# A routed block's first class of token tiles goes from 16 to 18 tiles, and both expert stages run 79 tiles instead of 80

## What was changed

The last block's first class holds token tiles 0 to 17 and the second 18 to 27; the third is as it was. The first class is now chosen in two pieces (tiles 0 to 15, then 16 and 17). Its two count results, 288 columns each, no longer fit one bank of 512 columns, so they go to two banks and are copied out by two instructions instead of one. Its count stands four turns later in TensorE's order. The rows of token tiles 16 and 17 share the four ring places of the first class, and the twelve other places are taken by token tiles 18 to 29. Both blocks run 79 expert tiles instead of 80 (`USED`); in the first block the eightieth tile of `grouped` is still stored, with the row numbers written by `number_out`. The number of scatters within attention's turns and `BEFORE_ROOT` are as they were.

```diff
@@ -27,7 +27,7 @@
...
-    CUT = (0, 16, 28, NT)
+    CUT = (0, 18, 28, NT)
@@ -36,7 +36,8 @@
...
-    DONE_1 = CUT[2] * TOPK + E
+    USED = NE_T - 1
+    DONE_1 = CUT[2] * TOPK + E - 1
@@ -60,7 +61,7 @@
...
-    COUNTED = CUT[1] // 2 + 4
+    COUNTED = CUT[1] // 2 + 3
@@ -240,7 +241,8 @@
...
-        row_places += [gathered_rows[:, r, :, :] for r in range(NT - len(row_places))]
+        FREE_AGAIN = len(row_places)
+        row_places += [gathered_rows[:, r, :, :] for r in range(NT - FREE_AGAIN)]
@@ -260,7 +262,7 @@
...
-                tb.copied = wd_flat[:, 8 * n:10 * n]
+                tb.copied = [wd_flat[:, (8 + k) * n:(9 + k) * n] for k in range(2)]
@@ -323,13 +325,17 @@
...
+        def last_in(r):
+
+            return CUT[1] - 1 - (CUT[1] - 1 - r) % RING
+
...
-            return 16 * (len(range(r, n, PLACES_Y)) + (NE_T // RING if r < RING else 0))
+            return 16 * (len(range(r, n, PLACES_Y)) + len(range(r, USED, RING)) * (r < RING))
@@ -361,7 +367,7 @@
...
-            return not isinstance(j, int) or 0 <= j < NE_T
+            return not isinstance(j, int) or 0 <= j < USED
@@ -377,14 +383,14 @@
...
-                   (-2, T, 7), (-2, T, 8), (-1, SCORE, 6), (-2, T, 9), (0, COUNT, 0), (-1, SCORE, 7), (-2, PV, 1),
-                   (-2, T, 10), (-2, T, 11), (-1, SCORE, 8), (-1, SCORE, 9), (-2, PV, 2), (0, V, 0), (-2, PV, 3),
+                   (-2, T, 7), (-2, T, 8), (-1, SCORE, 6), (-2, T, 9), (-1, SCORE, 7), (-2, PV, 1),
+                   (-2, T, 10), (-2, T, 11), (0, COUNT, 0), (-1, SCORE, 8), (-1, SCORE, 9), (-2, PV, 2), (0, V, 0), (-2, PV, 3),
...
-                    (10, T, 10), (12, CC, 0), (10, T, 11), (10, PV, 2), (12, MID_K, 0), (11, PRESET, 10), (11, PRESET, 11), (10, PV, 3), (12, V, 0), (13, NORM, 0), (12, V, 1),
+                    (10, T, 10), (10, T, 11), (12, CC, 0), (10, PV, 2), (12, MID_K, 0), (11, PRESET, 10), (11, PRESET, 11), (10, PV, 3), (12, V, 0), (13, NORM, 0), (12, V, 1),
@@ -563,12 +569,12 @@
...
-        def count_class(pe, a, dst):
+        def count_class(pe, a, before, total):
             pe.wait_ge(l["picks_ready"], a + 1)
-            n, ts = WIDE[a] * E, CLASS[a]
-            nc.tensor.matmul(dst[:, 0:n], tri[:, :], picks[:, ts, :].rearrange("p t e -> p (t e)"), start=True, stop=True)
-            nc.tensor.matmul(dst[:, n:2 * n].rearrange("p (e t) -> p e t", e=E), ones[:, :],
+            ts = CLASS[a]
+            nc.tensor.matmul(before, tri[:, :], picks[:, ts, :].rearrange("p t e -> p (t e)"), start=True, stop=True)
+            nc.tensor.matmul(total.rearrange("p (e t) -> p e t", e=E), ones[:, :],
                              picks[:, ts, :].rearrange("p t e -> p e t"), start=True, stop=True).then_inc(l["counts_done"], 1)
@@ -593,11 +599,11 @@
...
                         pe.wait_ge(at["left_ready"], 2 * (b + 1))
-                        count_class(pe, 0, bankA)
+                        count_class(pe, 0, *[b_[:, 0:WIDE[0] * E] for b_ in (bankB, bankA)])
                 elif kind == COUNT:
...
                         pe.wait_ge(l["gated"], 2 * B)
-                        count_class(pe, 1, bank[6])
+                        count_class(pe, 1, *[bank[6][:, k * WIDE[1] * E:(k + 1) * WIDE[1] * E] for k in range(2)])
                 elif kind == PASSED:
@@ -617,7 +623,7 @@
...
                     if b == COUNTED:
-                        pe.wait_ge(l["counts_ready"], 1)
+                        pe.wait_ge(l["counts_ready"], 2)
                     for u in range(2):
@@ -732,8 +738,9 @@
...
                 act.wait_ge(at["o_transposed"], 2 * B)
-            elif t >= CUT[2]:
-                act.wait_ge(at[f"gathered{t % RING}"], landed_rows(CUT[1] - RING + t % RING))
+            elif t >= FREE_AGAIN:
+                r = t - FREE_AGAIN
+                act.wait_ge(at[f"gathered{r}"], landed_rows(last_in(r)))
             nc.scalar.activation(row_places[t][:, :, 0:H], x_sb[:, t, :].unsqueeze(1).broadcast_to([P, TOPK, H]), ACT.Identity,
@@ -771,7 +778,8 @@
...
                         act.wait_ge(l["counts_done"], 1)
-                        nc.scalar.copy(table[0].copied, bankA[:, :]).then_inc(l["counts_ready"], 1)
+                        for copied, counted in zip(table[0].copied, (bankB, bankA)):
+                            nc.scalar.copy(copied, counted[:, 0:WIDE[0] * E]).then_inc(l["counts_ready"], 1)
                 elif kind == ROW_L:
@@ -835,7 +843,7 @@
...
-        CHOSEN_AT = ((CUT[1],), (CUT[1] + 8, CUT[2]), (CUT[3],))
+        CHOSEN_AT = ((CUT[1] - 2, CUT[1]), (CUT[2] - 4, CUT[2]), (CUT[3],))
@@ -871,7 +879,7 @@
...
             if a == 0:
-                dve.wait_ge(l["counts_ready"], 1)
+                dve.wait_ge(l["counts_ready"], 2)
             else:
@@ -980,10 +988,12 @@
...
-        ROUTE_FROM = (CUT[1] // 2, 5)
-        STEPS_AT = {(CUT[1] // 2, 5): 2, (CUT[1] // 2, 7): 2, (CUT[1] // 2 + 1, 7): 2}
-        STEPS_AT.update({(CUT[1] // 2 + 2, n): 2 for n in (5, 7)})
-        STEPS_AT.update({(CUT[1] // 2 + 3, n): 2 for n in (1, 3)})
+        CHOICE_0 = CUT[1] // 2 - 1
+        ROUTE_FROM = (CHOICE_0, 5)
+        STEPS_AT = {(CHOICE_0, 5): 2, (CHOICE_0, 6): 2, (CHOICE_0, 7): 2, (CHOICE_0 + 1, 0): 2, (CHOICE_0 + 1, 1): 2, (CHOICE_0 + 1, 5): 2,
+                    (CHOICE_0 + 1, 6): 3, (CHOICE_0 + 1, 7): 3, (CHOICE_0 + 2, 0): 3, (CHOICE_0 + 2, 1): 3}
+        STEPS_AT.update({(CHOICE_0 + 2, n): 2 for n in (5, 7)})
+        STEPS_AT.update({(CHOICE_0 + 3, n): 2 for n in (1, 3)})
@@ -1133,7 +1143,7 @@
...
-        blended_by = [j for j in range(BLEND_FROM, NE_T) if j % RING]
+        blended_by = [j for j in range(BLEND_FROM, USED) if j % RING]
@@ -1144,7 +1154,7 @@
...
-                        sp.wait_ge(at[f"gathered{r}"], landed_rows(CUT[1] - RING + r))
+                        sp.wait_ge(at[f"gathered{r}"], landed_rows(last_in(r)))
@@ -1164,14 +1174,14 @@
...
                     for r in range(PLACES_Y):
-                        sp.wait_ge(yl_returned[r], returns(r, (DONE_0, DONE_1, NE_T)[a]))
+                        sp.wait_ge(yl_returned[r], returns(r, (DONE_0, DONE_1, USED)[a]))
                 if t >= LATE:
...
             loaded = 0
-            for j in range(NE_T):
+            for j in range(USED):
                 load(j)
...
@@ -1263,17 +1273,17 @@
...
             read_expert(0)
-            for j in range(NE_T + 1):
-                if j + 1 < NE_T:
+            for j in range(USED + 1):
+                if j + 1 < USED:
                     transpose_in(j + 1)
-                if j < NE_T:
+                if j < USED:
                     gate_up_mm(j)
-                if j + 1 < NE_T:
+                if j + 1 < USED:
                     read_expert(j + 1)
...
                 else:
-                    count_class(pe, 2, bank[4])
+                    count_class(pe, 2, *[bank[4][:, k * WIDE[2] * E:(k + 1) * WIDE[2] * E] for k in range(2)])
                     pe.wait_ge(at["left_ready"], 2 * B)
...
@@ -1547,7 +1557,7 @@
...
-            loops = (NE_T - alone - 1) // body
+            loops = (USED - alone - 1) // body
...
@@ -1748,7 +1758,7 @@
...
-            for r in range(RING):
+            for r in range(USED - (NK - 1) * RING):
@@ -1831,6 +1841,11 @@
...
                 nc.vector.tensor_copy(ye[r][:, 0:H], bank[6 + r % 2][:, 0:H]).then_inc(s["ye_ready"], 1)
+
+            def number_out(r, j):
+                dve.wait_ge(ye_stored[r], stores(j))
+                nc.vector.tensor_scalar(ye[r][:, H:W].bitcast(U32), ye[r][:, H:W].bitcast(U32), float(RING * P), None, ALU.add)\
+                    .then_inc(s["ye_ready"], 1)
@@ -2005,7 +2020,7 @@
...
             attn_part(dve, NORM, 0, 0)
-            expert_round(NK - 1, range(RING, RING + 1))
+            number_out(USED % RING, USED)
```

More of the change, by code:

```diff
@@ L1214, in last_pool @@
                 scatter_up_to(t + 1)
-            for j in range(returned_tiles, NE_T):
+            for j in range(returned_tiles, USED):
                 give_back(j)
@@ L1319, in last_scalar @@
                 nc.scalar.activation(silu[:, u, :], bank[2 + u][:, 0:I], ACT.Silu).then_inc(l["silu_ready"], 1)
-                if j + 2 < NE_T:
+                if j + 2 < USED:
                     weights_in(j + 2)
@@ L1360, in last_vector @@
             combined = 0
-            for j in range(tiles, NE_T + 1):
+            for j in range(tiles, USED + 1):
                 expert_tile(j)
@@ L1413, in first_pool @@
             begin, apart = DONE + 2 * RING - 1, 6
-            for j in range(SURE, NE_T):
+            for j in range(SURE, USED):
                 fetch(j)
@@ L1624, in first_tensor @@
                 steps(m, range(alone, alone + body))
-            steps(loops, range(alone, NE_T + 1 - loops * body))
+            steps(loops, range(alone, USED + 1 - loops * body))
         @block.tensor
```

## The computation

```python
x = x + 0.5 * ffn(layernorm(x))      # first block
x = x + attn(layernorm(x))           # 16 heads of 16, causal
x = x + 0.5 * ffn(layernorm(x))      # last block

def ffn(h):                          # 16 experts, the best 2 of each token
    p = sigmoid(h @ gate_w.T); p = p / p.sum(-1)
    w, idx = top_k(p, 2);      w = w / w.sum(-1)
    # for each chosen expert e: y = (silu(h @ gate[e]) * (h @ up[e])) @ down[e]
    return sum_k w[k] * y[idx[k]]
```

## Where the time went without the edit

| | |
|---|---|
| median of 3 runs | 720.06 us (719.13 to 720.29) |
| profiled execution, its own time | 717.37 us |
| its span in the trace | 715.6 us |
| TensorE matmul busy | 622.0 us (87%) |
| VectorE busy | 524.0 us (73%) |
| ScalarE busy | 441.0 us (62%) |
| GpSimd busy | 409.2 us (57%) |
| granted TensorE clock, mean | 0.96 |
| VectorE busy between 420 and 470 us, in attention | 45.97 us (92%) |
| VectorE's two mixing instructions for one token tile at the end (L1345, L1347) | 0.48 us each |
| first block, from its start to the start of attention | 0 to about 205 us |
| attention | about 205 to 561 us |
| last block's expert stage and the final mix | about 566 to 716 us |

### Its profile

How to read it: one execution, slowest core, us unless ns; L and a number is a source line. 1 busy time by engine, 2 the same in 40 slices (tenths; PEclk the granted TensorE clock), 3 DMA queues, 4 the chain that set the end, 5 groups by cost and what they waited for, 6 DMA issues and landing times.

```text
span 715.6 us, 17097 instructions
## 1 busy us (share of the span) xinstructions
PE 622.0 (87%) x5232; PEld 500.0 (70%) x5233; DVE 524.0 (73%) x1657; ACT 441.0 (62%) x1087; POOL 409.2 (57%) x542
## 2 busy tenths in 40 slices
PE   2738999999867999999999989989987699999980
PEld 2527889999745777677777756766664489999970
DVE  6888664444559888788888899898798564444886
ACT  1625467767524767666666665666877686676750
POOL 6205356667554556555555565427776877777770
PEclk9957999999999999999999999999999899999995
DMA  8794355566865444334543433424462546666989
GB/s 265 230 357 132 102 165 173 169 185 177 160 172 159 128 133 119 108 99 129 137 120 109 132 87 104 121 78 133 139 222 74 195 147 215 204 187 202 375 306 316
DMA packets 96919, 121.02 MB, mean 169 GB/s; under 512 B 12352, under 2 KB 83280, under 8 KB 96848
## 3 DMA queue, kind: packets, MB, share of 16 engines
q1 hardware_dynamic: 82992, 81.82, 37.2%
q0 software_dynamic: 13824, 38.29, 19.0%
q10 hardware_dynamic: 32, 0.02, 0.0%
HBM read 51.99 MB, written 38.34 MB: 126 GB/s over the span
## 4 chain that ended last, share of the span: by engine, by line
PE 62%; DVE 18%; POOL 5%; ACT 5%; DMA 4%; issue 4%; DVEq 0%; SPq 0%; ACTq 0%; POOLq 0%
PE bank L1250 10%; PE bank L1565 8%; PE bank L614 7%; PE bank L1262 4%; PE bank L690 4%; PE bank L1572 4%; PE bank L623 4%; PE bank L710 4%; DVE mx L1070 4%; PE bank L669 2%; PE bank L1240 2%; PE bank L1556 2%; ACT pr L819 2%; POOL pr L536 2%; DMA spare<-normed,source 2%
## 5 line engine op out<-in xcount | busy, mean ns | idle before, releaser
L1070 DVE TENSOR_REDUCE mx<-bank 128x2 f32<-128x512 f32 (+1 forms) x192 | 125.9, 683 | 10.7 <-PE bank L646 7.3
L1400 POOL DMA_INDIRECT spare<-normed,source x80 | 76.6, 957 | 78.2 <-PE bank L1556 47.1
L819 ACT ACTIVATE pr<-bank 128x512 f32<-128x512 f32 x192 | 101.4, 610 | 26.1 <-PE bank L669 13.8
L536 POOL TENSOR_SCALAR_AFFINE_SELECT pr<-pr 128x512 f32<-128x512 f32 x112 | 69.9, 647 | 43.2 <-ACT pr L819 42.6
L1206 POOL DMA_INDIRECT returned<-shared,source x80 | 78.0, 976 | 24.4 <-issue 18.0
L1250 PE MATMUL bank<-xeT,shared 128*128 128x128 f32 x640 | 86.7, 279 | 5.2 <-ACT xeT L1303 5.2
L1565 PE MATMUL bank<-xeT,shared 128*128 128x128 f32 x640 | 87.0, 280 | 0.1
L1250 PEld LDWEIGHTS bank<-xeT,shared 128*128 128x128 f32 x640 | 79.8, 196 | 5.5 <-issue 5.4
L1565 PEld LDWEIGHTS bank<-xeT,shared 128*128 128x128 f32 x640 | 80.0, 196 | 0.5 <-issue 0.5
L444 POOL DMA_INDIRECT gathered_rows<-grouped,slot x64 | 68.9, 1076 | 14.9 <-issue 12.1
L1827 DVE TENSOR_TENSOR act_rows<-bank,act_rows 128x128 f32<-128x128 f32 x80 | 23.3, 292 | 59.2 <-ACT act_rows L1696 58.8
(11 more groups left out here) (349 smaller groups left out, 1506.3 us busy)
## 6 DMA issues: line engine op xcount, KB each, us to landing
shared<-parts SPq DMA_DIRECT2D x154, 128.0 KB
grouped<-pr SPq DMA_DIRECT2D x80, 132.0 KB
spare<-grouped SPq DMA_DIRECT2D x80, 132.0 KB, 2.7
spare<-parts SPq DMA_DIRECT2D x70, 128.0 KB
shared<-returned SPq DMA_DIRECT2D x32, 256.0 KB, 5.5
normed<-shared SPq DMA_DIRECT2D x8, 512.0 KB, 3.3
wgu_sb<-_L_ffn_gate_up_proj_dram SPq DMA_DIRECT2D x8, 512.0 KB, 8.8
wd_sb<-in_L_ffn_down_proj_dram SPq DMA_DIRECT2D x8, 512.0 KB
```

The costliest lines, as they stand in the source:

```text
L536: nc.gpsimd.affine_select(out=m, in_=m, compare_op=ALU.is_ge, fill=0.0, base=0, pattern=[[0, 4], [1, P]], channel_multiplier=-1).then_inc( ...
L819: nc.scalar.activation(dst.rearrange("p h n -> p (h n)"), bank[n % 3][:, :], ACT.Exp).then_inc(at["exp_ready"], 1)
L1070: nc.vector.tensor_reduce(mx[:, u, h0:h0 + nh], bank[3 + n % 2][:, :].rearrange("p (h k) -> p h k", h=nh), AX.X, ALU.max).then_inc(at["max ...
L1400: nc.gpsimd.indirect_dma_start(xe[r], None, normed, bass.IndirectOffsetOnAxis(source[:, j:j + 1], 0)).then_inc(xe_loaded[r], 16)
```

## Forecast, written ahead of the run

Both expert stages were taken as bound by TensorE, with the cost between attention and the last stage. The terms -1.5 - 1.2 + 3.8 + 1.0 = +2.1 us gave 722.2 us, range 718.3 to 725.2.

## Measured

Slower: a run takes 1.3% more time than it did.

The changed kernel takes 727.61 us (median of 4 runs, 723.09 to 731.31) against 719.6 us of the kernel before (4 runs, 716.9 to 720.29). The ratio is 1.0126, with a 95% interval from 1.0077 to 1.0174: slower by about 1.3%. Both kernels vary with the granted clock of the run, and the profiled execution of the changed kernel is its fastest one: 723.09 us at a mean granted clock of 0.954 (its four runs have 0.946 on average), with a span of 721.3 us, 5.7 us longer than the span before, whose clock is 0.96.

A forecast was written before the change was run, and what follows sets the result against it.

The forecast's parts named there:

- the first block's tile: First block's expert stage, bound by TensorE: dropping one expert tile gives 1.5 us back ahead of attention.
- attention, +1.0 us: In attention, VectorE gets about 12 small instructions for the choice's second piece and wider ones: 1 us added, an estimate.
- The scatters ahead of the root: Between attention and the last stage, GpSimd makes 12 scatters instead of 8, so the root comes 3.8 us later.
- the scatters behind the root have slack: On GpSimd after its last root: the scatters saved there have slack, so the sum gives them no term.
- The last block's tile: Last block: dropping one expert tile gives only 1.2 us, an estimate, as the final mix has one token tile more.

## Review

### Why the prediction was wrong

**The main cause.** The wider first class made the kernel slower. With 18 token tiles in the class and all 80 expert tiles kept, the kernel took 728.6 us against 720.4 us, 1.0130 times the time before (interval 1.0073 to 1.0187), as much as the full change with 1.0126 (1.0077 to 1.0174), and at nearly the clock of the kernel before (0.952 against 0.954). The traces of the change show three places. Batches 8 to 10 of attention are 4.5 us longer (68.34 us before, 72.87 us after; 72.55 us with all 80 tiles, at a clock of 1.00 throughout). Four more scatters stand ahead of GpSimd's last root and cost 4.04 us. And the first load of results waits for 52 returned tiles instead of 48, which stalls TensorE 1.4 us at the first mix (2.99 us from one gate matmul to the next, instead of 1.55). Dropping the two expert tiles should have given some 3 us back, and did not show in the time.

**The direction and the size.** The prediction said slower, 722.2 us in a range from 718.3 to 725.2 us, a loss of 2.1 us. Measured were 727.6 us, a loss of 8.0 us. The direction was right; the size was less than a third of the measured one. Against the two traces, whose spans differ by 5.7 us, the four terms of the sum come out so: of the first block's tile, -1.5 us predicted, 0.2 us is left when batch 8 of attention begins (418.35 against 418.51 us); attention, +1.0 us predicted, is +4.2 us; the scatters, +3.8 us predicted, are +4.04 us; the last stage and the end of the program, -1.2 us predicted, are -2.4 us. The first two are what failed.

**What the clock adds.** This is an estimate. In 19 runs of the kernel before, a straight line through time and mean granted clock falls by 4.1 us for each 0.01 of clock (4.6 us in another 23 runs). The full change has a mean clock of 0.946 over its runs, the kernel before 0.954 and 0.956 in the two sets. That is 3 to 4.5 us of the 8.0 us, part of it inside the traced 5.7 us. The prediction had no term for it.

**The scatters ahead of the root: right.** The prediction counted 12 scatters instead of 8, at 1.26 us each, and a root 3.8 us later. In the traces the root comes 1.37 us behind its input before and 5.41 us after, so 4.04 us are the scatters' own, on top of the 4.06 us by which the input is late. The idle 1.21 us were indeed used: the scatters follow one another without that gap. It is on the path: TensorE waits 8.8 us for the copy behind that root, instead of 5.16 us. With 8 scatters again, the root came 0.4 us after its input.

**That the scatters behind the root have slack: wrong.** The prediction gave no value to the four scatters that move from behind the root to the front of it. It left out what GpSimd does after them, and that the gate of the first mix grows. It returns the results of the expert tiles, one each 1.26 us, with a backlog from the scatters: in the kernel before, the 48th return starts at 655.72 us, 8.9 us after VectorE began to copy that tile's result. VectorE's mixing of the first class may start when that class's returns are in, and these are now 52, four returns or 5.1 us more. VectorE waited 0.64 us at the first mix in the kernel before, so there was no slack at all; the changed kernel waits 1.89 us. Moving four scatters behind the root made that wait 5.66 us, and the whole kernel then took 729.4 us, no better than the change. Only with the mix also begun four expert tiles later did the kernel get faster than the change: 1.0064 times the time before. This step misled about what the order of the scatters is worth; it does not explain why the loss was larger than predicted, as the last stage gave back more than was counted.

**Attention, +1.0 us: the term was mis-sized.** It was +4.2 us in the traces, and this is the largest miss. The choice of two token tiles as a piece of its own is 14 instructions on 32 columns. The prediction counted about 12 small instructions and took 1 us for them, as an estimate; the lengths of the 14 add up to 3.5 us. In the batch that holds them, batch 9, TensorE waits 3.4 us for VectorE, 0.5 us in the kernel before: 2.3 us for maxima that now come later, and 1.1 us before its count, until the second piece's picks are ready. The batch grew from 21.29 to 24.36 us at a clock of 1.00. With the same schedule on a first class of 16 token tiles, it was 24.5 us against 21.3 us with the choice in one piece. The two neighbouring batches add 0.9 and 0.2 us at a clock of 1.00 in the kernel with all 80 tiles; which part of the wider class makes these was not separated.

VectorE of the changed kernel in order of time: an operation of the first piece, on 16 token tiles, and two of the second, on 2:

```profile
436.58 0.42 DVE L865 TENSOR_TENSOR wd_sb<-wd_sb,first 128x256 bf16<-128x256 bf16 x1
...
449.38 0.17 DVE L863 TENSOR_TENSOR wd_sb<-wd_sb,rev 128x32 bf16<-128x32 bf16 x1
...
450.28 0.19 DVE L865 TENSOR_TENSOR wd_sb<-wd_sb,first 128x32 bf16<-128x32 bf16 x1
```

An eighth of the columns takes 0.19 us (0.38 us in the first round, at 446.26 us) where all of them take 0.42 us. The Trainium skill, page "VectorE: DVE Perf Modes", section "The TRN2 errata — SBUF-src ops pay a fixed extra latency per instruction", says that each such instruction pays a fixed part, so that small pieces are dear; the trace agrees.

**The first block's tile, -1.5 us: the clock took it back.** In the trace of the full change the gain is there at first. The same eight matmuls of attention start 1.65 us earlier than before, and then run 3.69 us at half clock instead of 2.00 us. Before, and after:

```profile
223.34 2.00 PE L623 MATMUL bank<-wv,anT 128*128 128x272 f32 x8
```

```profile
221.69 3.69 PE L629 MATMUL bank<-wv,anT 128*128 128x272 f32 x8
```

The variance of attention's first batch is ready at 255.31 us, against 255.27 us before. With 79 tiles in both blocks and nothing else changed, the kernel was slower than before: ratio 1.0047 (1.0011 to 1.0082), at a mean clock of 0.945 against 0.954. With 79 tiles in the last block alone it was not: 0.9989 (0.9955 to 1.0023), at 0.957 against 0.956. These two intervals touch, but the clocks agree over all kernels: the five with 79 tiles in the first block have means from 0.942 to 0.947 (40 runs), and the three with 80 there, the kernel before among them, have 0.952 to 0.957 (58 runs). By the line above, the lower clock with 79 tiles in both blocks (0.9450 against 0.9535) costs 3.5 us, an estimate, more than the 3 us that two tiles can give. So dropping the tile in the first block goes with a lower clock. A kernel with that tile alone dropped was not run.

The Trainium skill, page "TensorE: Matmul & The Clock Gate", section "What's actually happening", says that the clock's monitor runs on freely and does not start with the kernel, so that the same kernel differs from run to run. That it differs, the runs confirm: 23 runs of the kernel before have mean clocks from 0.942 to 0.962 and times from 714.6 to 724.7 us. That the monitor is the reason, no run here shows.

**The last block's tile, -1.2 us: not contradicted, not confirmed.** Dropped there alone, the kernel took 716.8 us against 718.2 us, which is inside the interval. In its trace the last block takes 147.7 us from the first gate matmul to the end, against 149.5 us before, and what lies behind the last gate matmul is 0.5 us longer, as the prediction had argued. In the full change the stage takes back 0.8 us and the end 1.6 us more; that token tiles 16 and 17 are mixed from results that come earlier would explain the second, but was only argued.

**What stays open.** Why the clock is lower when the first block is one tile shorter was not settled: whether by the moment at which the following gaps begin, or by something else that the shorter loop changed. With 18 token tiles, 79 and 80 expert tiles took 727.6 and 728.6 us at mean clocks of 0.946 and 0.952, which fits a gain of the tiles that the clock takes back, but the two are within their spread.

### What to carry to other kernels

Work that is moved between stages is to be followed on its engine to the end: what matters is not only when it is done, but which later items of the same queue it pushes back, and which gate counts them. A condition that grows from 48 to 52 items costs four intervals of the engine that serves them, and 0.6 us of wait at that gate in the old profile says that there is no slack at all. Many small instructions are to be priced from rows of their own size: 14 of them made a batch of attention 3 us longer here, not 1. The gain ahead of attention was taken back by the clock here, so time such a change on its own, over ten runs or more, and compare the mean clocks beside the times.

### What the runs showed of the hardware

Where the clock falls, it is at 1.2 GHz instead of 2.4 GHz, a clock of 0.50 in the windows; eight matmuls of 2.00 us then took 3.69 us. How often it falls is not fixed by the program: 23 runs of one kernel had mean clocks from 0.942 to 0.962. The spread that comes with it, 10 us between the fastest and the slowest, is larger than each single term of this change.

The kernel with 79 tiles in both blocks, and so 1.5 us less of dense matmuls ahead of attention, had a lower mean clock, 0.945 against 0.954, and was no faster for it. GpSimd's scatters and returns of 128 rows follow one another every 1.26 us, 0.96 us busy and 0.30 us between.
